# Edge scatter begun inside the ranking stage, and parameter loads issued there too

**Profile.** One profiled execution on the slowest core, in us unless ns is written; L12 is line 12 of the kernel. 1 busy time (PEld: TensorE's weight loads), 2 busy tenths in 40 slices (PEclk: granted clock), 3 DMA queues, 4 the chain that ended last, 5 costly groups with the idle time before them and its releaser, 6 DMA issues. The chain is left out here.

```text
span 3888.2 us, 57876 instructions
## 1 busy us (share of the span) xinstructions
PE 3077.6 (79%) x14649; PEld 2270.1 (58%) x14649; DVE 2446.1 (63%) x5072; ACT 1175.5 (30%) x3754; POOL 2088.3 (54%) x1771
## 2 busy tenths in 40 slices
PE   6660332788778998968759999997999998899988
PEld 1110000555554443356548789877879887877987
DVE  9980996555553335678644764872675685387376
ACT  0000220122222223457513344332434332333433
POOL 1000774888800000067747778727778773777873
PEclk9975555555555559978856986995896898599599
DMA  0001443222204444579813863762683584188276
GB/s 18 19 19 26 137 142 123 35 44 44 45 28 145 145 118 111 138 226 323 276 44 101 280 220 83 259 230 54 202 283 115 179 259 168 49 282 273 51 212 179
DMA packets 317984, 552.59 MB, mean 142 GB/s; under 512 B 89101, under 2 KB 89419, under 8 KB 317627
## 3 DMA queue, kind: packets, MB, share of 16 engines
q1 hardware_dynamic: 228155, 471.47, 36.5%
q0 software_dynamic: 78400, 52.30, 8.2%
q10 hardware_dynamic: 11200, 25.91, 2.4%
HBM read 267.89 MB, written 281.55 MB: 141 GB/s over the span
## 5 line engine op out<-in xcount | busy, mean ns | idle before, releaser
L766 POOL DMA_INDIRECT layer_msg<-m_tab,kept_other x1176 | 1348.2, 1146 | 546.8 <-issue 329.6
L741 PE MATMUL layer_ps_ring<-layer_msg,layer_oh 128*128 x7140 | 1132.7, 330 | 161.1 <-issue 63.5
L741 PEld LDWEIGHTS layer_ps_ring<-layer_msg,layer_oh 128*128 128x128 f32 x7140 | 1091.5, 243 | 252.6 <-issue 250.7
L721 DVE TENSOR_TENSOR layer_oh<-kept_lanes,kept_match 128x1024 f32<-128x1024 f32 x450 | 550.4, 1225 | 666.0 <-PE layer_ps_ring L741 666.0
L751 ACT ACTIVATE layer_mean<-layer_ps_ring,kept_inv 128x64 f32<-128x64 f32 x2400 | 525.1, 330 | 1235.9 <-PE layer_ps_ring L741 1235.9
L337 POOL DMA_INDIRECT sorted<-early_pay,early_spot x196 | 207.7, 1060 | 663.8 <-POOLq L93 604.3
L337 POOL DMA_INDIRECT sorted<-attr_attr,early_spot x196 | 194.0, 990 | 431.2 <-POOLq L93 371.8
L766 POOL DMA_INDIRECT msg_own<-h_tab,early_other x196 | 327.0, 1669 | 104.8 <-issue 58.3
L741 PE MATMUL edges_ps_ring<-msg_own,edges_oh 128*128 x1190 | 245.5, 395 | 91.8 <-DVE edges_oh L721 70.1
L741 PEld LDWEIGHTS edges_ps_ring<-msg_own,edges_oh 128*128 128x128 f32 x1190 | 234.6, 303 | 111.9 <-issue 111.9
L751 ACT ACTIVATE edges_mean<-edges_ps_ring,kept_inv 128x64 f32<-128x64 f32 x400 | 87.5, 330 | 451.9 <-PE edges_ps_ring L741 451.9
(11 more groups left out here) (247 smaller groups left out, 4243.4 us busy)
## 6 DMA issues: line engine op xcount, KB each, us to landing
layer_y<-y_tab SPq DMA_DIRECT2D x200, 256.0 KB, 4.2
m_tab<-layer_m SPq DMA_DIRECT2D x100, 512.0 KB, 4.2
layer_turned_in<-t_tab SPq DMA_DIRECT2D x150, 256.0 KB, 4.2
y_tab<-layer_y SPq DMA_DIRECT2D x150, 256.0 KB, 3.4
z_tab<-layer_mean SPq DMA_DIRECT2D x150, 256.0 KB, 3.3
layer_z<-z_tab SPq DMA_DIRECT2D x150, 256.0 KB, 3.1
m_tab<-fin_m SPq DMA_DIRECT2D x50, 512.0 KB
t_tab<-layer_rows_t SPq DMA_DIRECT2D x100, 256.0 KB, 3.1
```

The source lines that it names most:

```text
L721: self.nc.vector.tensor_tensor(self.oh[:, at % 3], self.k.lanes[:, :].unsqueeze(1).to_broadcast([P, 8, P]), self.k.match[:, d, 8 * n:8 * n ...
L741: add = self.nc.tensor.matmul(self.ring[:, bass.ds(place, D)], self.oh[:, hot % 3, q, :], msg[:, bass.ds(chunk, D)], start=False, stop=Tru ...
L766: self.nc.gpsimd.indirect_dma_start(out=to(q), out_offset=None, in_=table, in_offset=bass.IndirectOffsetOnAxis(ap=index(q), axis=0), **({" ...
```

**Old kernel.**

- time, median of 3 runs: 3891.73 us (3890.82 to 3892.69)
- profiled execution's own time: 3890.17 us
- its span in the profile: 3888.2 us
- mean granted TensorE clock: 0.743
- busy share of the span: PE 79%, PEld 58%, VectorE 63%, ScalarE 30%, GpSimd 54%

**Reference program.**

```python
h = jnp.maximum(_layernorm(x), 0.0)
# L0: per edge a message, mean by destination, then two products with batch norm
msg = h[src] + edge_attr_64
agg_mean = segment_sum(msg, dst, N) / jnp.maximum(deg, 1.0)[:, None]
z = (1.0 + eps[0]) * h + agg_mean
z = relu(_batchnorm(z @ W1 + b1, gamma1, beta1))
x = x + relu(_batchnorm(z @ W2 + b2, gamma2, beta2))
h = jnp.maximum(_layernorm(x), 0.0)
# L1: three layers of means in both directions of the edges
for l in range(3):
    out1 = _seg_mean((h @ lin1_w[l].T)[src], dst, n)
    out2 = _seg_mean((h @ lin2_w[l].T)[dst], src, n)
    h = relu(h @ root_w[l].T + root_b[l] + out1 + out2)
    xs.append(h)
x = x + concatenate(xs) @ final_w.T + final_b
```

**Change tried.** The parameter loads are issued by SyncE inside `rank_first`, behind the load of `edge_attr`; what is left of their stage turns the weights. The places are worked out in five pieces (after 8, 16, 24, 32 and 49 groups of ranks), and GpSimd scatters the first 28 groups within `rank_first`, as soon as `edge_attr` is there and the group's piece is done. The other 21 are scattered in `normalise_input` as before. The loops over groups of ranks are written out instead of looped, and the columns are scattered in the order of the ranks.

```diff
+    def spots(self, dve, a, b, done):
+        so, eng = self.so, self.nc.vector
+        of = lambda x: x.rearrange("p (h c) -> p h c", h=2)[:, :, 2 * a:2 * b]
...
+        dve.wait_ge(self.ranked, B * b)
+        ch.link(eng.tensor_copy(whole, of(so.rank[:, :])))
...
+        eng.tensor_copy(of(so.spot[:, :]), of(self.part_f[:, 1, :])).then_inc(done, 1)

+    def scatter(self, pool, g):
+        s = g % 4
+        if g >= 4:
+            pool.wait_ge(self.scattered[s], (g // 4) * 16 * B)
+        for c in [chunk(g, i) for i in range(B)]:
+            self.nc.gpsimd.indirect_dma_start(out=self.so.tables[self.d], ...)

+SPOTTED = (8, 16, 24, 32, CG)
+EARLY = 28

 def rank_first(nc, k, so, a):
             def _(sp):
                 sp.dma_start(so.attr[0:127, :, 0:D], edge_attr[0:127 * C, :].rearrange("(p c) d -> p c d", c=C)).then_inc(attr_here, 16)
                 sp.dma_start(so.attr[127:128, 0:E - 127 * C, 0:D], edge_attr[127 * C:E, :].rearrange("(p c) d -> p c d", p=1)).then_inc(attr_here, 16)
+                load_parameters(nc, k, so, a, sp)
                 sp.wait_ge(attr_here, 32)
             def _(pool):
                 nc.gpsimd.memset(so.attr[:, :, 0:D], 0.0).then_inc(attr_cleared, 1)
+                pool.wait_ge(attr_here, 32)
+                pool.wait_ge(ends_there, 3)
+                for g in range(EARLY):
+                    pool.wait_ge(spotted, sum(p <= g for p in SPOTTED) + 1)
+                    sc.scatter(pool, g)
             def _(dve):
-                by_group(dve, group, 1, CG)
-                rk.spots(dve)
+                rk.ends(dve, ends_there)
+                for g in range(CG + 1):
+                    if g < CG:
+                        rk.one_hot(dve, g, g % 4)
+                    if g >= 1:
+                        rk.read(dve, g - 1, (g - 1) % 4)
+                    if g in SPOTTED:
+                        rk.spots(dve, [0, *SPOTTED][SPOTTED.index(g)], g, spotted)

 def normalise_input(nc, k, so, x, table):
             def _(pool):
-                sc.scatter(pool)
+                for g in range(EARLY, CG):
+                    sc.scatter(pool, g)
+                sc.all_there(pool)

-def load_parameters(nc, k, a):
+def turn_parameters(nc, k, so):
             def _(t):
-                t.wait_ge(loaded, 16 * PARAMETER_LOADS)
+                t.wait_ge(so.parameters, 16 * PARAMETER_LOADS)
```

More of the change, by code:

```diff
@@ L269, in __init__ @@
         self.order = s.sem("rank_order")
+        self.spotting = Chain(nc.vector, self.order)
     def second_start(self, dve):
@@ L304, in read, with ends @@
                                                 op0=ALU.is_equal, op1=ALU.mult, accum_out=self.so.rank[:, c]).then_inc(self.ranked, 1)
-    def spots(self, dve):
+    def ends(self, dve, done):
         nc, so, d = self.nc, self.so, self.d
-        ch = Chain(dve, self.order)
-        dve.wait_ge(self.ranked, C)
         pay = so.attr[:, :, D:W_ROW] if d == 0 else so.pay
[L312 to L320, removed]
+        nc.vector.tensor_copy(pay[:, :, 0], so.key[:, 1 - d, :]).then_inc(done, 1)
+        nc.vector.tensor_copy(pay[:, :, 1], so.key[:, d, :]).then_inc(done, 1)
+        nc.vector.memset(pay[:, :, 2:4], 0.0).then_inc(done, 1)
@@ new lines, in spots @@
+    def spots(self, dve, a, b, done):
+        so, eng = self.so, self.nc.vector
+        of = lambda x: x.rearrange("p (h c) -> p h c", h=2)[:, :, 2 * a:2 * b]
+        whole, low, high = of(self.whole[:, :]), self.part[:, 0, :], self.part[:, 1, :]
+        ch = self.spotting
+        dve.wait_ge(self.ranked, B * b)
+        ch.link(eng.tensor_copy(whole, of(so.rank[:, :])))
+        eng.tensor_scalar(of(low), whole, 127, None, ALU.bitwise_and)
+        ch.link(eng.tensor_scalar(of(high), whole, 7, None, ALU.logical_shift_right))
+        eng.tensor_copy(of(self.part_f[:, 0, :]), of(low))
+        ch.link(eng.tensor_copy(of(self.part_f[:, 1, :]), of(high)))
+        ch.link(eng.scalar_tensor_tensor(out=of(self.part_f[:, 1, :]), in0=of(self.part_f[:, 0, :]), scalar=float(C), in1=of(self.part_f[:, 1, :]), op0=ALU.mult, op1=ALU.add))
+        eng.tensor_copy(of(so.spot[:, :]), of(self.part_f[:, 1, :])).then_inc(done, 1)
@@ L323, with __init__ @@
 class Scatter:
-    def __init__(self, nc, so, s, d):
+    def __init__(self, nc, so, d, scattered):
         self.nc, self.so, self.d = nc, so, d
         self.rows = so.attr if d == 0 else so.pay
[L329 to L337, removed]
+        self.scattered = scattered
@@ L338, in scatter, with all_there @@
+    def scatter(self, pool, g):
[3 more added lines that the diff above has]
+        for c in [chunk(g, i) for i in range(B)]:
+            self.nc.gpsimd.indirect_dma_start(out=self.so.tables[self.d], out_offset=bass.IndirectOffsetOnAxis(ap=self.so.spot[:, c:c + 1], axis=0), in_=self.rows[:, c, :], in_offset=None).then_inc(self.scattered[s], 16)
+    def all_there(self, pool):
         for s in range(4):
             pool.wait_ge(self.scattered[s], ((CG - 1 - s) // 4 + 1) * 16 * B)
-def rank_first(nc, k, so, src, dst, edge_attr):
+SPOTTED = (8, 16, 24, 32, CG)
@@ new lines, with load_parameters, load @@
+EARLY = 28
+def load_parameters(nc, k, so, a, sp):
+    n = [0]
+    col = lambda v: v.rearrange("(p o) -> p o", o=1)
+    row = lambda v, cnt: v.rearrange("(o n) -> o n", o=1).to_broadcast([P, cnt])
+    def load(to, of):
+        n[0] += 1
+        sp.dma_start(to, of).then_inc(so.parameters, 16)
+    for twice in range(2):
+        for i, w in enumerate(("root_w", "lin1_w", "lin2_w")):
+            load(so.wn[:, 3 * i:3 * i + 3, twice, :], a["L1_gnn_" + w].rearrange("l o i -> o l i"))
+        load(so.wn[:, 9:13, twice, :], a["L1_gnn_final_w"].rearrange("o (l i) -> o l i", l=4))
+    load(k.w1[:, :], a["L0_gnn_W1"])
+    load(k.w2[:, :], a["L0_gnn_W2"])
+    for to, of in ((k.b1, "b1"), (k.gamma1, "gamma1"), (k.beta1, "beta1"), (k.b2, "b2"), (k.gamma2, "gamma2"), (k.beta2, "beta2")):
+        load(to[:, :], col(a["L0_gnn_" + of]))
+    load(k.one_eps[:, :], row(a["L0_gnn_eps"], 1))
+    load(k.final_b[:, :], row(a["L1_gnn_final_b"], D))
+    for l in range(LAYERS):
+        load(k.root_b[:, l, :], a["L1_gnn_root_b"][l:l + 1, :].to_broadcast([P, D]))
+    assert n[0] == PARAMETER_LOADS
@@ L344, in rank_first @@
+def rank_first(nc, k, so, a):
     with Scope(nc, "rank") as s:
@@ L355, in rank_first @@
         attr_here = s.sem("attr_here")
+        ends_there = s.sem("ends_there")
+        spotted = s.sem("spotted")
         ct = Count(nc, k, so, s, 0)
         rk = Rank(nc, k, so, s, 0)
+        sc = Scatter(nc, so, 0, so.scattered)
         with nc.Block() as block:
@@ L364, in _ @@
                 sp.wait_ge(memset_done, 1)
-                for d, ends_of in enumerate((dst, src)):
+                for d, ends_of in enumerate((a["dst"], a["src"])):
                     sp.dma_start(so.key[0:127, d, :], ends_of[0:127 * C].rearrange("(p c) -> p c", c=C)).then_inc(loaded, 16)
@@ L369, in _ @@
                 sp.wait_ge(attr_cleared, 1)
+                edge_attr = a["edge_attr_64"]
                 sp.dma_start(so.attr[0:127, :, 0:D], edge_attr[0:127 * C, :].rearrange("(p c) d -> p c d", c=C)).then_inc(attr_here, 16)
                 sp.dma_start(so.attr[127:128, 0:E - 127 * C, 0:D], edge_attr[127 * C:E, :].rearrange("(p c) d -> p c d", p=1)).then_inc(attr_here, 16)
+                load_parameters(nc, k, so, a, sp)
                 sp.wait_ge(attr_here, 32)
@@ L402, in _ @@
                 rk.second_start(dve)
-                def group(g, s):
-                    back(rk.one_hot, dve, g, s, 0, CG)
-                    back(rk.read, dve, g, s, 1, CG)
-                by_group(dve, group, 1, CG)
-                rk.spots(dve)
+                rk.ends(dve, ends_there)
[6 more added lines that the diff above has]
+                        rk.spots(dve, [0, *SPOTTED][SPOTTED.index(g)], g, spotted)
             @block.tensor
@@ L414, in _ @@
                 rk.begin(t)
-                by_group(t, lambda g, s: rk.prefix(t, g, s), n=CG)
+                for g in range(CG):
+                    rk.prefix(t, g, g % 4)
 def sorted_tables(nc, k, so, d, rows_of):
@@ L632, in normalise_input @@
         stored = [s.sem(f"stored{i}") for i in range(2)]
-        sc = Scatter(nc, so, s, 0)
+        sc = Scatter(nc, so, 0, so.scattered)
         ct = Count(nc, k, so, s, 1)
@@ L819, in _ @@
                             rk.read(dve, r, r % 4)
-                rk.spots(dve)
+                rk.ends(dve, spotted)
+                rk.spots(dve, 0, CG, spotted)
             @block.scalar
@@ L1401, in finish_first @@
         h_seen = s.sem("h_seen")
-        sc = Scatter(nc, so, s, 1)
+        sc = Scatter(nc, so, 1, [s.sem(f"scattered{u}") for u in range(4)])
         with nc.Block() as block:
@@ L1495, in _ @@
             def _(pool):
-                sc.scatter(pool)
-def load_parameters(nc, k, a):
+                for g in range(CG):
+                    sc.scatter(pool, g)
+                sc.all_there(pool)
```

(18 more changed lines are left out.)

**Forecast.** The prediction took the load of edge_attr to bound the ranking stage and hold back the early scatters. 133 us lost less 17 gained put 116 on 3892, or 4008 us; it forecast 4005 us, range 3970 to 4030.

**Effect.** The edit cost 2.8% of the run time.

The kernel with the change took 3997.77 us (median of 4 runs, 3987.72 to 4007.45) against 3891.28 us for the kernel before beside it: a ratio on record of 1.0278 (the quotient of the two medians is 1.0274), with a 95% interval of 1.026 to 1.0297. It is slower by 106.5 us. The profiled execution took 3987.72 us, the fastest of the four, with a span of 3985.6 us.

The account below looks back on a forecast made before the run.

Parts of the forecast that it names:

- The bound of the ranking stage: Ranking stage: bound by the load of edge_attr, 12.9 to 357.8 us at 18 GB/s, while the ranks end near 282.
- The loss at the stage's end: End of ranking stage: barrier waits for 112 scatters, some 144 us, then weights turn; layer norm starts 133 us later.
- The gain in the layer norm's stage: Layer norm's stage: with only 84 scatters left it ends on VectorE, about 17 us shorter.
- the sum: Whole kernel: 133 - 17 = 116 us more, behind which nothing changes, giving 4008 us.
- The parameter loads: SyncE's queue: they come behind edge_attr, so they land about when they did, near 378 us.
- The other side: Ranking stage: edge_attr arrives early, 28 groups scatter beside the ranks, layer norm starts near 310; about 3800 us; faster 0.04.

**Why the prediction was right.**

**The main cause.** The kernel got slower by 106.5 us (ratio 1.0278, 1.026 to 1.0297) because the scatters that were meant to run beside the ranks could not start until `edge_attr` had landed, at 361 us. The ranks were done at 282. The 112 early scatters then ran for 141 us in a stage whose barrier held every other engine, instead of beside 237 us of layer norm. This is shown from both sides: with the change as it is but all scatters left to the layer norm's stage the loss was gone (3888.36 us, ratio 1.0000), and with the same 28 groups scattered early but the load of `edge_attr` cut into two DMAs, so that it lands in time, the kernel took 3780.02 us.

**The bound of the ranking stage.** The prediction read that the load, not the ranks, ends this stage, from one SyncE entry of 344.81 us and a stretch of 76 us without computing. This was right. The entry is 344.66 us after the change, and GpSimd's wait for `edge_attr` is 349.0 us.

**The loss at the stage's end.** It was put at 133 us: a start at 361, 144 us of scatters at 1.29 us each, and 11 us for the turned weights. Measured: 361.0, 141 us at 1.26 us each, and 17 us; the layer norm starts 135.7 us later. The scatters go slightly quicker than was read beside VectorE, and the step between the stages is longer than its estimate; that the two errors nearly cancel is luck.

**The gain in the layer norm's stage.** It was put at 17 us, the distance from VectorE's last work near 621 to the last scatter at 638. This term was too small. VectorE in fact waited 26.58 us there, to 647.11, some 9 us past the last scatter. After the change it waits 1.28 us, and its own work in the stage is 1.3 us shorter, so the gain is 26.6 us. So 135.7 - 26.6 = 109 us reach the next stage, against the 116 of the sum; the measured medians differ by 106.5.

**What was left out on both sides.** Between the end of a last scatter and the next stage's first work there is a stretch that the prediction put at nothing in its gain and, as it seems, too short in the 11 us of its loss. Before the change it is 9.8 us at the end of the layer norm's stage (637.3 to 647.1); after it, 10.1 us at the end of the ranking stage (502.3 to 512.3). It is not the moving of the scatter's data: the DMA engines moved the last of it by about 638 and 503, and then next to nothing until the next stage. What fills the stretch is not shown; with half as many groups scattered early it was 5.5 us. The longer step (6 us of loss) and the larger gain (9.6 us) pull in opposite ways, so their errors cancel in part, and that part is luck.

**The parameter loads.** They were forecast to land about when they did, near 378, as they stand behind `edge_attr` in the same queue. They were issued from 357.65 to 369.6 instead of from 361.86, and landed by about 374. With all scatters left to the layer norm's stage, that stage starts 4 us sooner, and this is inside the noise of the whole.

**The other side.** The prediction's way to a faster kernel was an early `edge_attr`, priced at about 3800 us, and held unlikely as no row gave a reason for it. When the load was cut into two DMAs, so that it does come early, the kernel took 3780.02 us. The mechanism was right and the price 20 us too high: the layer norm starts at 295, not 310, and its stage is 26.8 us shorter, not 17.

**What the prediction did not ask** is why the load takes 345 us. Its rows held a sign: a DMA share of 0.06 of 16 engines is one engine's worth, at 18 GB/s. The first 127 partitions were loaded by one DMA. The Trainium skill says in "DMA: Bandwidth & Descriptors", section "Why a DMA increments its semaphore by 16 and not by 1", that a DMA is spread over the largest number up to 16 that divides the slowest dimension of both sides, and that 127 partitions get one engine. The runs here agree: cut into 112 and 15 partitions the same rows of 256 B occupied the queue for 39 us instead of 345, with the DMA engines at a share of 1.00. The kernel before with only this cut took 3810.75 us against 3887.68 (ratio 0.9818). It was not tried how far a further cut would go.

**What to carry to other kernels.**

Before work is moved into a stage's idle time, find what makes it idle: here it was the very data that the moved work needed, so the idle time could not be used, and the work came behind it. Work in front of a barrier costs its full length unless another engine is busy beside it for as long: here 14 more groups, 56 scatters, cost 72.6 us. A DMA share near 1/16 in a stretch with one large load is a sign to look at how its outer dimension divides, and this may be worth more than the reordering (76.9 us gained by cutting the load into two DMAs alone, 106.5 us lost by the change).

**What the runs showed of the hardware.**

The load on 127 partitions ran at 18 GB/s and a DMA share of 0.06, and held the next entry of the same queue for 344.8 us; on 112 and 15 partitions the engines were at a share of 1.00 and 147 GB/s in the stretch of the load. VectorE and TensorE worked alike beside either: from 13 to 60 us VectorE was busy 46.66 us and TensorE about 36 us at a granted clock of 1.00, and the change's last places were written at 282.3 us with the load on 127 partitions and at 284.1 us with it on 112 and 15.

A scatter of one column took nearly the same time alone and beside VectorE: on average 1.26 us from start to start in the idle stage after the change, 1.28 us beside the ranks with the load cut in two, and 1.29 us beside the layer norm in the kernel before.

After the last scatter of a stage, 9.8 us passed to the next stage's first work in the kernel before and 10.1 us after the change, and the DMA engines moved next to nothing behind the first microsecond of it. With half as many scatters early it was 5.5 us. What fills it is not shown.
